# Layer 0's opening and weight queue, w2's place, and attention's values beside ones

### What is the reference?

```python
xn = _layernorm(x)
# layer 0: softmax over an axis of length 1 is 1, so attention is (xn @ wv.T) @ wo.T summed over the
# sequence; the feed-forward part normalises xn again and has int32 weights with scales for 128 rows
h = _layernorm(xn) * ln_gamma + ln_beta
z = silu(h @ ((fc1_q - 128) * fc1_scales) + fc1_bias) @ ((fc2_q - 128) * fc2_scales) + fc2_bias
x = x + L0_attn(xn) + (xn + 0.5 * z)
# layer 1: 16 causal heads of 64, and a feed-forward part with 8-bit floats, side by side
xn = _layernorm(x)
q, k, v = split(einsum('btc,hdc->bhtd', xn, w_qkv))
attn = softmax(where(causal, q @ k.T * 64 ** -0.5, -inf)) @ v
hq = float_quantize(relu(xn @ w1.T + b1), 4, 3)
f = float_quantize(hq @ float_quantize(w2, 4, 3).T + float_quantize(b2, 5, 10), 5, 10)
x = x + attn @ w_proj.T + b_proj + f
```

### What was edited?

Layer 0's opening: x's first slab comes in four pieces, the normalisation is done in pieces of 1024 columns, its second result lies in the place of the later Y (stage_d), and GpSimd makes the casts of slabs 1 to 3 and adds xn to x. The first quarter runs its halves in the order FIRST, and slab 3's normalisation lies between VectorE's evictions. The first 16 weight units land in eight buffers, later ones in two. GpSimd's queue loads wvo with nothing between; w2 is read in halves of 2048 columns during layer 1's projections into ZI, which now lies in the last slab of the place of Q and K, so VectorE writes that slab only when all 16 copies are done. The squares' sums take one matmul with a block-diagonal of ones (OB) instead of two. V lies in blocks of 192 columns per two heads (values, 64 ones, values), so one matmul gives values and denominators of a head; the sums are copied out of PSUM (CB) and divided later. The plan lets output tiles follow each other more closely.

```diff
-PJ_GAP = 2
+PJ_GAP = 1
+VCUT = 86
+HELD = 8
-    c.ZI = at("ZI", 4096, F32, RT)
+    c.ZI = at("ZI", 4096, F32, RX + 48 * KB)
+def v_ones(c, kb, p, h):
+    t, o = v_block(c, kb, p)
+    return t[:, o + 64 * h:o + 64 * h + 128]
+FIRST = [("a", 0), ("a", 1), ("a", 2), ("b", 0), ("b", 1), ("a", 3), ("b", 2), ("b", 3)]
+LATER = [("a", 0), ("a", 1), ("a", 2), ("a", 3), ("b", 0), ("b", 1), ("b", 2), ("b", 3)]
+SLOTS = [0, 1, 2, 3, 4, 5, 6, 7, 0, 1, 4, 5, 6, 7, 0, 1] + [0, 1] * 24
...
 # SyncE: the weight queue
-        if u >= 2:
-            e.wait_ge(c.sDQ, u - 1)
+        v = slot_before(u)
+        if v is not None:
+            e.wait_ge(c.sDQ, v + 1)
...
-        if u in (3, 5, 7):
-            load_x((u - 1) // 2)
+        if u == 3:
+            load_x(1)
+        if u == 7:
+            e.wait_ge(c.sDQ, 4)
+            load_x(2)
+        if u == 13:
+            e.wait_ge(c.sDQ, 12)
+            load_x(3)
...
 # GpSimd
+    def cast_x(i):
+        e.wait_ge(c.sX[i], 16)
+        if i == 3:
+            e.wait_ge(c.sDQ, 14)
+        e.tensor_copy(out=hs(c, i), in_=xs(c, i)).then_inc(c.sXC, 1)
+    def add_xn(i):
+        for k in range(4):
+            e.wait_ge(c.sXN, 8 * i + 2 * k + 2)
+            e.tensor_tensor(out=xs(c, i, 2 * k, 2), in0=xs(c, i, 2 * k, 2),
+                            in1=c.TT[:, 1024 * k:1024 * (k + 1)], op=ALU.add).then_inc(c.sPX, 1)
+    for i in range(3):
+        cast_x(i + 1)
+        add_xn(i)
+    add_xn(3)
     e.wait_ge(c.sHA, 32)
-    load_vo(0)
-    load_vo(1)
-    for m in range(2, 16):
+    e.wait_ge(c.sUD, 16)
+    for m in range(16):
         load_vo(m)
-        if m % 2 == 0:
-            quant((m - 2) // 2)
-    quant(7)
...
+    e.wait_ge(c.sSP[3], 16)
+    load_w2(0)
+    load_w2(1)
+    for k in range(16):
+        quant(k)
...
 # TensorE: the norms, and values with denominators
-        for h in range(2):
-            r = slice(64 * h, 64 * h + 64)
-            mm = e.matmul(bank(c, 4 + 2 * (m % 2) + h), c.ON[r, :], c.SQN[r, o:o + W], start=True, stop=True)
-        mm.then_inc(c.sNT, 1)
+        e.matmul(bank(c, 4 + m % 4), c.OB[:, :], c.SQN[:, o:o + W], start=True, stop=True).then_inc(c.sNT, 1)
...
-        for pb, ones in ((4, False), (5, True)):
-            for b in range(2):
-                kb = k + b
-                lo = max(0, 128 * (kb - 4 * s))
-                for h in range(2):
-                    vo = 1024 * kb + 128 * p + 64 * h
-                    o = 2048 * (t % 2) + 1024 * b + 512 * h
-                    mm = e.matmul(c.PS[64 * h:64 * h + 64, 512 * pb + lo:512 * pb + W],
-                                  c.ON[:, 64 * h:64 * h + 64] if ones else c.V[:, vo:vo + 64],
-                                  c.PT[:, o + lo:o + 512],
-                                  start=(kb == 0), stop=(kb == 4 * s + 3))
+        for b in range(2):
+            kb = k + b
+            lo = max(0, 128 * (kb - 4 * s))
+            for h in range(2):
+                o = 2048 * (t % 2) + 1024 * b + 512 * h
+                mm = e.matmul(bank(c, 4 + h, lo, W - lo), v_ones(c, kb, p, h), c.PT[:, o + lo:o + 512],
+                              start=(kb == 0), stop=(kb == 4 * s + 3))
...
 # VectorE
     for s in range(NS):
         e.wait_ge(c.sSP[s], 16)
+        if s == 3:
+            e.wait_ge(c.sZC, 16)
...
+    def take_out(u, t):
+        e.wait_ge(c.sPV, t + 1)
+        if u >= 1:
+            e.wait_ge(c.sNM, u)
+        e.tensor_copy(out=c.CB[0:64, :], in_=c.PS[0:64, 2048:2560])
+        e.tensor_copy(out=c.CB[64:128, :], in_=c.PS[64:128, 2560:3072]).then_inc(c.sCP, 1)
+    def divide(u):
+        s, p = divmod(u, 8)
+        if s >= 2 and p == 0:
+            e.wait_ge(c.sFT, order.index(("pj", s - 2, NCH - 1)) + 1)
+        e.wait_ge(c.sCP, u + 1)
+        e.wait_ge(c.sLR, 3 * u + 3)
+        e.tensor_tensor(out=ao(c, s, p), in0=c.CB[:, :], in1=c.RR[:, :], op=ALU.mult).then_inc(c.sNM, 1)
```

More of the change, by code:

```diff
@@ L270, in over, with v_block, v_heads, ao @@
     return ap.unsqueeze(1).broadcast_to([128, k, W])
+def v_block(c, kb, p):
+    n = 8 * kb + p
+    return (c.VA, 192 * n) if n < VCUT else (c.VB, 192 * (n - VCUT))
+def v_heads(c, kb, p, n):
+    t, o = v_block(c, kb, p)
+    return bass.AP(t, o, [[t.shape[1], 128], [192, n], [128, 2], [1, 64]])
+def v_ones(c, kb, p, h):
+    t, o = v_block(c, kb, p)
+    return t[:, o + 64 * h:o + 64 * h + 128]
+def ao(c, s, p):
+    o = 1024 * p + W * (s % 2)
+    return c.AO[:, o:o + W]
 def ln_small(c, i, k):
@@ L287, in ld, with runs, at_run, tile_of @@
 def ld(i, k):
-    return 5 * i + k if i < 4 else 20 + 9 * (i - 4) + k
+    return 9 * (i - 4) + k
+FIRST = [("a", 0), ("a", 1), ("a", 2), ("b", 0), ("b", 1), ("a", 3), ("b", 2), ("b", 3)]
+LATER = [("a", 0), ("a", 1), ("a", 2), ("a", 3), ("b", 0), ("b", 1), ("b", 2), ("b", 3)]
+def runs(j):
+    return FIRST if j == 0 else LATER
+def at_run(kind, j, s):
+    return 64 * j + 8 * runs(j).index((kind, s))
+def tile_of(i):
+    kind, s = runs(i // 64)[i % 64 // 8]
+    return kind, i // 64, s, i % 8
+SLOTS = [0, 1, 2, 3, 4, 5, 6, 7, 0, 1, 4, 5, 6, 7, 0, 1] + [0, 1] * 24
+def turn(u):
+    return SLOTS[:u + 1].count(SLOTS[u])
+def slot_before(u):
+    return max((v for v in range(u) if SLOTS[v] == SLOTS[u]), default=None)
+def unit_q(c, u):
+    b = SLOTS[u]
+    if b < 2:
+        return c.QI[:, 1024 * b:1024 * (b + 1)]
+    if b < 6:
+        o = [8192, 10240, 12288, 14336][b - 2]
+        return c.XI[:, o:o + 1024]
+    o = 6144 + 1024 * (b - 6)
+    return c.HI[:, o:o + 1024]
+def unit_s(c, u):
+    b = SLOTS[u]
+    if b < 2:
+        return c.SC[:, 1024 * b:1024 * (b + 1)]
+    if b < 6:
+        o = [8192, 10240, 12288, 14336][b - 2] + 1024
+        return c.X[:, o:o + 1024]
+    o = 6144 + 1024 * (b - 6)
+    return c.YF[:, o:o + 1024]
+def stage_d(c, i, g, n=1):
+    o = 2048 * i + W * (g % 4)
+    return c.YF[:, o:o + W * n]
 def sp_program(c, e):
@@ L374, in pool_program @@
     e.memset(c.OM[:, :], 1.0 / D)
-    e.memset(c.ON[:, :], 1.0).then_inc(c.sME, 1)
+    e.memset(c.OB[:, :], 0.0).then_inc(c.sME, 1)
+    e.wait_ge(c.sME, 1)
+    e.memset(c.OB[0:64, 0:64], 1.0).then_inc(c.sME, 1)
+    e.wait_ge(c.sME, 2)
+    e.memset(c.OB[64:128, 64:128], 1.0).then_inc(c.sME, 1)
+    e.wait_ge(c.sME, 3)
     def load_vo(m):
@@ L381, in load_vo, with load_w2 @@
                     in_=c.wvo[128 * m:128 * (m + 1), :]).then_inc(c.sW[m % 2], 16)
+    def load_w2(k):
+        r, h = divmod(k, 2)
+        e.dma_start(out=c.ZI[:, 2048 * h:2048 * (h + 1)],
+                    in_=c.w2l[128 * r:128 * (r + 1), 2048 * h:2048 * (h + 1)]).then_inc(c.sZL[h], 16)
     def quant(k):
[L384 to L390, removed]
-        e.wait_ge(c.sZC, k + 1)
-        e.dma_start(out=c.w28[128 * k:128 * (k + 1), :], in_=c.ZO[:, :]).then_inc(c.sZS[k % 2], 16)
+        r, h = divmod(k, 2)
+        e.wait_ge(c.sZL[h], 16 * (r + 1))
+        if k >= 2:
+            e.wait_ge(c.sZS[h], 16 * r)
+        e.tensor_copy(out=c.ZO[:, 2048 * h:2048 * (h + 1)], in_=c.ZI[:, 2048 * h:2048 * (h + 1)],
+                      saturate=False).then_inc(c.sZC, 1)
+        e.wait_ge(c.sZC, k + 1)
+        e.dma_start(out=c.w28[128 * r:128 * (r + 1), 2048 * h:2048 * (h + 1)],
+                    in_=c.ZO[:, 2048 * h:2048 * (h + 1)]).then_inc(c.sZS[h], 16)
+        if k + 2 < 16:
+            load_w2(k + 2)
+    def cast_x(i):
[4 more added lines that the diff above has]
+    def add_xn(i):
+        for k in range(4):
+            e.wait_ge(c.sXN, 8 * i + 2 * k + 2)
[5 more added lines that the diff above has]
+    add_xn(3)
     e.wait_ge(c.sHA, 32)
-    e.wait_ge(c.sLD, ld(3, 5))
-    load_vo(0)
-    load_vo(1)
-    for m in range(2, 16):
+    e.wait_ge(c.sUD, 16)
+    for m in range(16):
         load_vo(m)
-        if m % 2 == 0:
-            quant((m - 2) // 2)
-    quant(7)
     def load_w(k, dst, sem):
@@ L416, in pool_program @@
     load_w(1, c.W2B, c.sWK)
+    e.wait_ge(c.sLD, ld(7, 9))
+    for t, n in ((c.VA, VCUT), (c.VB, 128 - VCUT)):
+        e.memset(bass.AP(t, 64, [[192 * n, 128], [192, n], [1, 64]]), 1.0).then_inc(c.sVO, 1)
+    e.wait_ge(c.sSP[3], 16)
[3 more added lines that the diff above has]
+        quant(k)
     order = tile_order(c)
     a_order = [x[2] if x[0] == "f1" else 32 + x[2] for x in order if x[0] != "f2"]
-    e.wait_ge(c.sLD, ld(7, 9))
+    e.wait_ge(c.sQT, 88)
     def load_a(a):
@@ L442, in stats @@
         bm, b2 = ln_banks(i)
[L443 to L446, removed]
+        if 1 <= i < 4:
+            e.wait_ge(c.sXC, i)
+        else:
+            e.wait_ge(c.sXB, 4 if i == 0 else i + 1)
+        e.wait_ge(c.sSQ, i + 4)
+        if i >= 6:
+            e.wait_ge(c.sLD, ld(i - 2, 5))
+        elif i >= 2:
+            e.wait_ge(c.sSB, 4 * (i - 1))
         for g in range(NCH):
@@ L473, in a0_unit, with first_half, second_half @@
         mt.then_inc(c.sA0, 1)
-    e.wait_ge(c.sME, 1)
+    def first_half(j, s):
+        e.wait_ge(c.sHA, 8 * (s + 1))
+        e.wait_ge(c.sDQ, 16 * j + 8)
```

(275 more changed lines are left out.)

142 lines of the change are left out of this document (66 added, 76 removed).

### What did one profiled run look like?

The page is one execution under the profiler, slowest core; times in us unless marked ns, Lnnn a source line. Parts: engine busy times, 40 slices in busy tenths (PEclk is TensorE's granted clock), DMA queues, the critical chain, the costliest instruction groups (busy, mean ns, idle before and its releaser), DMA issues.

```text
span 1615.3 us, 20376 instructions; the slowest of 8 cores (1593.6 to 1615.3 us)
## 1 busy us (share of the span) xinstructions
PE 1441.0 (89%) x7424; PEld 587.9 (36%) x7424; DVE 651.5 (40%) x869; ACT 552.3 (34%) x597; POOL 135.5 (8%) x212
## 2 busy tenths in 40 slices
PE   1566987798699999999999899899999999999997
PEld 0222433334244444333333333333333333333332
DVE  5775432242144469765564312432123321233113
ACT  3554012102201324323324344434443444444441
POOL 0000002301210000000001100111001100012000
PEclk8778998999799999999999999999999999999998
DMA  9634548766774455200026412865137731486214
GB/s 249 221 92 130 153 117 258 218 193 195 229 244 151 108 156 146 63 1 1 0 39 95 77 53 82 154 124 85 53 77 152 128 75 40 104 162 111 55 53 117
DMA packets 62303, 192.27 MB, mean 119 GB/s; under 512 B 7040, under 2 KB 7168, under 8 KB 59392
## 3 DMA queue, kind: packets, MB, share of 16 engines
q0 software_dynamic: 28512, 73.41, 25.0%
q1 hardware_dynamic: 33696, 117.56, 23.1%
HBM read 222.40 MB, written 20.97 MB: 151 GB/s over the span
## 4 chain that ended last, share of the span: by engine, by line
PE 67%; DMA 14%; DVE 7%; issue 5%; ACT 4%; POOL 2%; SPq 0%; DVEq 0%; ACTq 0%; POOLq 0%
PE PS L596 14%; PE PS L582 13%; PE PS L501 8%; PE PS L634 8%; PE PS L553 7%; DMA ZI<-w2l 6%; PE PS L489 5%; DMA SC<-fc1s 4%; PE PS L614 4%; PE PS L547 3%; POOL ZO L390 1%; PE PS L528 1%; DVE W1B L813 1%; ACT RR L768 1%; DMA SC<-fc2s 1%
## 5 line engine op out<-in xcount | busy, mean ns | idle before, releaser
L779 ACT ACTIVATE PT<-PS,NBP 128x2048 bf16<-128x2048 f32 x96 | 188.8, 1967 | 257.9 <-PE PS L614 257.9
L489 PE MATMUL PS<-H,W1B 128*128 128x512 bf16 x1024 | 240.6, 397 | 29.7 <-ACT Y L696 12.6
L596 PE MATMUL PS<-H,WR 128*128 128x512 bf16 x1024 | 241.6, 385 | 13.5 <-DVE Y L1008 5.9
L582 PE MATMUL PS<-Y,BR 128*128 128x512 fp8e4 x1024 | 234.8, 380 | 5.6 <-DVE Y L1008 5.6
L501 PE MATMUL PS<-Y,W2B 128*128 128x512 bf16 x1024 | 226.2, 382 | 9.8 <-DVE X L886 9.6
L696 ACT ACTIVATE Y<-PS,CO 128x512 bf16<-128x512 f32 x128 | 86.8, 688 | 352.4 <-PE PS L489 352.4
L489 PEld LDWEIGHTS PS<-H,W1B 128*128 128x128 bf16 x1024 | 102.4, 101 | 160.5 <-issue 53.2
L425 POOL DMA_DIRECT2D WR<-wa x160 | 84.4, 528 | 883.0 <-PE PS L596 855.5
L785 ACT ACTIVATE PT<-PS,NBP 128x1024 bf16<-128x1024 f32 (+3 forms) x128 | 94.7, 790 | 170.0 <-PE PS L614 170.0
L1008 DVE TENSOR_SCALAR Y<-PS,CO 128x512 fp8e4<-128x512 f32 x128 | 95.1, 749 | 135.7 <-PE PS L596 135.7
L501 PEld LDWEIGHTS PS<-Y,W2B 128*128 128x128 bf16 x1024 | 100.3, 99 | 134.0 <-issue 16.9
(11 more groups left out here) (74 smaller groups left out, 972.9 us busy)
## 6 DMA issues: line engine op xcount, KB each, us to landing
WR<-wa POOLq DMA_DIRECT2D x160, 256.0 KB, 4.9
QI<-fc1q SPq DMA_DIRECT2D x32, 512.0 KB, 6.3
SC<-fc1s SPq DMA_DIRECT2D x32, 512.0 KB, 7.7
QI<-fc2q SPq DMA_DIRECT2D x32, 512.0 KB, 5.0
SC<-fc2s SPq DMA_DIRECT2D x32, 512.0 KB, 8.3
ZI<-w2l POOLq DMA_DIRECT2D x8, 2048.0 KB, 14.3
BR<-w SPq DMA_DIRECT2D x32, 512.0 KB, 3.2
X<-x SPq DMA_DIRECT2D x4, 2048.0 KB, 15.8
```

The costliest lines, as they stand in the source:

```text
L489: mm = e.matmul(bank(c, i % 4), c.W1B[:, 1024 * g + 128 * fo:1024 * g + 128 * (fo + 1)], hs(c, s, g, 1), start=(g == 0), stop=(g == NCH - 1))
L582: mm = e.matmul(pb, c.BR[:, 4096 * (b % 2) + 128 * g:4096 * (b % 2) + 128 * (g + 1)], c.Y1[:, W * g:W * (g + 1)], start=(g == 0), stop=(g ...
L596: mm = e.matmul(pb, c.WR[:, 1024 * (a % 4) + 128 * g:1024 * (a % 4) + 128 * (g + 1)], rhs, start=(g == 0), stop=(g == NCH - 1))
L779: e.activation(out=c.PT[:, 2048 * (t % 2):2048 * (t % 2 + 1)], in_=c.PS[:, 0:2048], func=AF.Exp, scale=0.125, bias=c.NBP[:, p:p + 1]).then ...
```

### What were the times without the change?

| | before |
|---|---|
| time, median of 3 runs | 1623.01 us (1613.51 to 1635.83) |
| span of the profiled core (slowest), whose own execution this is | 1615.3 us |
| busy: TensorE, VectorE, ScalarE, GpSimd | 1441.0, 651.5, 552.3, 135.5 us |
| TensorE busy, 0 to 40, 40 to 80, 80 to 120, 120 to 160 us | 6.52, 22.76, 25.31, 25.91 us |
| memory traffic in the first 40th of the span | 249 GB/s |
| TensorE busy, 200 to 460 us | 213.9 of 260 us |
| TensorE busy, 460 to 800 us | 338.9 of 340 us |
| TensorE busy, 1000 to 1615 us | 583.4 of 615 us |
| mean granted clock of TensorE, slowest core | 0.957 |

### What was expected?

The prediction took TensorE to bound all stages but layer 0's opening, where loads and VectorE's normalisation keep it waiting. Terms -45, -38, +10, -13 and -52 sum to -138 us, giving 1485 us, range 1450 to 1545.

### Did it help?

New time over old: 0.925, so faster.

The kernel takes 1497.45 us (median of 4 runs, 1495.1 to 1509.09) where the kernel before, in the same sessions, took 1628.59 us. The ratio is 0.925, 95% interval 0.918 to 0.932.

A forecast was written before the change was run, and what follows sets the result against it.

The forecast's parts named there:

- the opening: Layer 0's start to the second quarter's first matmul: that start moves from 229.5 to near 185 us, -45 us.
- w2's move: Layer 0's second and third quarters: w2's chain no longer delays the wvo loads, -38 us; its new place in the projections, +10.
- attention: Attention's values and denominators: 640 full-width matmuls take 117 us where V and ones took 177.6; less new hand-overs, -52 us.
- w2 in its new place: Layer 1's projections: w2 must end before the last slab's keys, its loads sum to 115 us; allowance +10 us.
- The norms: Key and query tiles: one norm matmul replaces two half ones, 2.15 us becomes 1.95, 64 times, -13 us.

### Why was the prediction right in the sum and wrong in its parts?

The forecast was 1485 us in a range of 1450 to 1545; 1497 was measured. That it came so near is luck in part: its terms added up to a gain of 138 us, and in the trace (118.5) the opening brought 42 us less than its term, w2's move 20 more than its two terms, and attention its term by another cause. The main causes of the gain are two hand-overs that stood in line in front of TensorE: w2's conversion ahead of the wvo loads, and the division of attention's values. With w2's conversion alone put back the changed kernel took 1552 us in place of 1497; with the new hand-over of the values alone the kernel before spent 750 us in attention in place of 785. The wide matmuls (values beside ones, one matmul where there were two of half width) add 17 to 20 us, and the single matmuls for the norms 14. The rebuilt opening brought 3.

- *The opening, forecast at -45 us, was -3 (-1 in the median of the eight cores).* The step that failed: "With a dequantization behind them and some gaps I put the second quarter's start near 185 us." It started at 226.4. Beyond 50 us of loads and 111 us of matmuls the forecast allowed 24 us. Measured were 22 ahead of the first matmul, 34 between it and the quarter's last, and 9.5 behind that.
  - Ahead: the first matmul came at 72.3 us, ten later than in the kernel before, with VectorE busy without a break from 40 to 80 us. Sums on GpSimd stretched VectorE's operations with two SBUF inputs, 0.69 us to as much as 2.8 and 1.23 to as much as 3.4. With the sums back on VectorE the first matmul came 7 us and the second quarter 10 us earlier (4 and 8 in the median of the cores), and the kernel took 1488 us. What the casts on GpSimd cost was not tried.
  - Between: 19 us of waits, 15.5 of them for normalised slabs from ScalarE, 7 us of the norms' own matmuls, and the rest at a granted clock of 0.93. No run took these apart.
  - Behind: the order that runs second halves early frees the first weights' place late, so eight units of the next quarter had to land through two buffers in the 28 us of the last two halves. TensorE waited 6.4 to 9.5 us on the eight cores, and 2.2 to 2.3 with half the bytes. What the order of the halves alone is worth was not tried.
- *w2's move away from the wvo loads, forecast at -38 us from the wait row alone, was -48 in the trace and 55 when undone.* Right in mechanism, short in size: 37.3 us of waiting for the wvo weights came back, and the clock in quarters 2 and 3 fell from 0.99 to 0.93, so that the same matmuls kept TensorE busy for 236 us in place of 226. Here a wait of TensorE also cost through slower matmuls around it.
- *w2 in its new place, forecast at +10 us, cost nothing.* Its loads, in halves of 1 MB with two under way, and its copies were done 38 us ahead of the tile that needs their place (last copy from 689.7 to 691.6 us, tile at 729.8).
- *The norms, forecast at -13 us, were -14.* A key or query tile followed the one before it by 2.15 us and now does by 1.94 us, 64 times. No run undid this alone; TensorE waited for 1.6 us in all there before, so the step is its own.
- *Attention, forecast at -52 us, was -53, by another way.* The failed step: "The halves evidently overlap in part, so 640 full-width matmuls of mean 435 columns cost 0.183 us each, 117 us, not half", set against 177.6 us of busy time. The busy time of such a group of rows is the union of pipelined matmuls and holds each run's tail, which overlaps the next work: eight narrow matmuls were busy for 0.62 and 0.60 us in their two rows, but the next work started 0.99 us after the first of them, and four wide ones took 0.88. That is 18 us in all, and the kernel took 20 us more with the wide matmuls split again. The other 35 us came from the hand-over, which the forecast had as a cost of some 8. Before, VectorE stood at the division for 116 us, in order, in front of tiles that TensorE was waiting to have evicted. With the new hand-over alone in the kernel before, that wait was 21 us (and 42 at the copy), TensorE's idle time in attention fell from 43 to 20 us, and its clock rose from 0.98 to 1.00.

The new layout also needs that hand-over: with the values divided straight from its two banks in PSUM (three operations for the reciprocal, two for the division), attention took 825 us, 40 more than before the change.

### What carries over to other kernels?

Price a run of matmuls by the time from its group's start to the next work's start in the timeline, not by the busy time of its rows. When an engine that works in order waits for a chain through another one, look at what stands behind it: take the result out first and finish it later. Moving work to an idle engine is not free when it slows the busy one: compare the durations of the busy engine's operations inside and outside the moved work.

### What did the runs show of the hardware?

A cast on GpSimd, with one input, delays VectorE as a sum does: an operation with two SBUF inputs, 0.69 us by itself, that started inside it took 4.09 us, until 0.55 us behind the cast's end (VectorE's timeline and GpSimd's, in the changed kernel):

```profile
36.36 4.09 DVE L994 SCALAR_TENSOR_TENSOR TT<-TT,LN 128x512 f32<-128x512 f32 x1
```

```profile
36.29 3.61 POOL L502 CAST H<-X 128x4096 bf16<-128x4096 f32 x1 [34.36 <-DMA X<-x]
```

Two 64-row matmuls of the norms, in different halves of the array's rows and different banks, took 0.32 us from the pair's start to the next tile (653.93 to 654.25 us in the kernel before), or 0.16 us each. One full matmul takes 0.22, and eight matmuls of 64 columns, two by two in the two column halves, took 0.124 each: the two row halves ran side by side less fully than the column halves did.
